# The order of expert output additions in the last attention stage of a four-layer model

**Profile.** How to read it: one execution, slowest core, us unless ns; L and a number is a source line. 1 busy time by engine, 2 the same in 40 slices (tenths; PEclk the granted TensorE clock), 3 DMA queues, 4 the chain that set the end, 5 groups by cost and what they waited for, 6 DMA issues and landing times. The chain is left out here.

```text
span 2004.2 us, 32861 instructions
## 1 busy us (share of the span) xinstructions
PE 1829.3 (91%) x9946; PEld 1012.3 (51%) x9946; DVE 1511.5 (75%) x4406; ACT 972.1 (49%) x2260; POOL 897.0 (45%) x1307
## 2 busy tenths in 40 slices
PE   6499997699989948987999999999999999999998
PEld 4233333455556633334566666644455555555543
DVE  6588886677747757997576677468877788888998
ACT  3267884476744415421577777633333333333332
POOL 1547771266623311111366677654544455434440
PEclk9689998799989969998899999999999999999999
DMA  8552224333530039911654555211313242432211
GB/s 285 143 126 39 38 23 76 110 104 85 128 89 22 22 92 179 200 49 51 179 169 150 154 162 159 87 62 45 96 61 97 90 129 83 138 103 77 63 32 29
DMA packets 240450, 201.86 MB, mean 101 GB/s; under 512 B 26868, under 2 KB 222874, under 8 KB 239640
## 3 DMA queue, kind: packets, MB, share of 16 engines
q1 hardware_dynamic: 222472, 171.36, 33.1%
q0 software_dynamic: 17376, 28.29, 5.3%
q10 hardware_dynamic: 432, 0.10, 0.0%
HBM read 116.80 MB, written 82.89 MB: 100 GB/s over the span
## 5 line engine op out<-in xcount | busy, mean ns | idle before, releaser
L2863 DVE SCALAR_TENSOR_TENSOR x<-f_m,f_gs,x 128x128 f32<-128x128 f32 x1024 | 353.3, 348 | 78.7 <-PE f_m L2688 52.7
L515 DVE TENSOR_REDUCE a_nmax<-a_s 128x1 f32<-128x512 f32 (+3 forms) x512 | 276.4, 585 | 80.4 <-PE a_s L321 26.5
L2236 POOL TENSOR_SCALAR a_lg<-a_lg,a_rinv 128x256 f32<-128x256 f32 (+1 forms) x256 | 225.3, 897 | 156.9 <-DVE a_rinv L2273 156.4
L2688 PE MATMUL f_m<-f_wo,f_oT 128*128 128x512 f32 x512 | 261.4, 595 | 1.8 <-DVE x L2863 1.0
L2636 POOL DMA_INDIRECT f_yg<-yslot,slot x160 | 151.6, 947 | 199.5 <-PE f_s L2722 98.1
L432 ACT ACTIVATE a_pT<-a_st 128x512 f32<-128x512 f32 (+3 forms) x512 | 226.9, 520 | 18.6 <-PE a_st L344 7.0
L318 PE MATMUL a_s<-t_kp,t_qp 96*128 96x512 bf16 (+3 forms) x512 | 163.7, 354 | 12.5 <-DVEq L499 12.0
L341 PE MATMUL a_st<-t_qp,t_kp 99*128 99x512 bf16 (+3 forms) x512 | 160.7, 349 | 2.2 <-ACT a_pT L432 1.5
L2816 ACT COPY f_pT<-f_t 128x512 f32<-128x512 f32 x128 | 75.2, 587 | 146.5 <-PE f_t L2730 121.4
L2863 DVE SCALAR_TENSOR_TENSOR f_val<-f_m,gate,f_val 128x128 f32<-128x128 f32 x336 | 113.4, 344 | 40.8 <-PE f_m L2688 27.1
L2688 PEld LDWEIGHTS f_m<-f_wo,f_oT 128*128 128x128 f32 x512 | 91.2, 190 | 97.9 <-issue 82.0
(11 more groups left out here) (429 smaller groups left out, 3816.7 us busy)
## 6 DMA issues: line engine op xcount, KB each, us to landing
a_band<-band SPq DMA_DIRECT2D x64, 512.0 KB, 4.3
band<-s_hole SPq DMA_DIRECT2D x16, 1032.0 KB
band<-a_rows SPq DMA_DIRECT2D x64, 256.0 KB, 3.7
yslot<-f_ys SPq DMA_DIRECT2D x45, 256.0 KB
f_xs<-spare_rows SPq DMA_DIRECT2D x9, 832.0 KB
w_gate_up<-f_wgu_in SPq DMA_DIRECT2D x4, 1536.0 KB, 14.7
t_qp<-parts SPq DMA_DIRECT2D x192, 32.0 KB
t_kp<-parts SPq DMA_DIRECT2D x192, 32.0 KB
```

The costliest lines, as they stand in the source:

```text
L515: v.tensor_reduce(nmax[:, h % 4, qt:qt + 1], s_ps[(b * H * QT + u) % R][:, 0:n], AX.X, ALU.max, negate=True)\
L2236: last = pool.tensor_scalar(lg[:, g % 2, half, p, c0:c0 + n], lg[:, g % 2, half, p, c0:c0 + n], rinv[:, g % 2, p, qt:qt + 1], None, ALU.mult)
L2688: pe.matmul(ps[:, :], left, w, start=True, stop=True).then_inc(full, 1)
L2863: ins = v.scalar_tensor_tensor(out, ps[:, e * P:(e + 1) * P], gate, out, ALU.mult, ALU.add)
```

**Old kernel.**

- time, median of 3 runs: 2006.86 us (2001.8 to 2008.41)
- profiled execution, its time: 2006.01 us
- profiled execution, its span: 2004.2 us
- TensorE (PE) busy: 1829.3 us, 91%
- VectorE (DVE) busy: 1511.5 us, 75%
- ScalarE (ACT) busy: 972.1 us, 49%
- additions to x, L2863: 1024, 353.3 us
- output products, L2688, two records each: 512 records, 261.4 us

**Computes.**

```python
q = jnp.einsum('bsd,hpd->bhsp', x, q_w.reshape(H, P, D))
k = jnp.einsum('bsd,hpd->bhsp', x, k_w.reshape(H, P, D))
xv = jnp.einsum('bsd,hedp->bshep', x, v_w.reshape(H, E, D, P))
v = jnp.einsum('bshep,bshe->bhsp', xv, gate_v)
att = jax.nn.softmax(jnp.einsum('bhqp,bhkp->bhqk', q, k) * SCALE, axis=-1)
ctx = jnp.einsum('bhqk,bhkp->bqhp', att, v)
weighted = ctx[:, :, :, None, :] * gate_o[..., None]
out = jnp.einsum('bshep,hepd->bsd', weighted, o_w.reshape(H, E, P, D))
```

**Change tried.** For the g whose output products all stand with score tiles that have no v product left (g = 10 to 30), each score tile gets one pair of two products of different token tiles, i and i + 2 for i = 0, 1, 4, 5, and an empty second pair. The last g has had such pairs before. The tiles u in question are 47 to 130.

```diff
     pairs[LAST] = [[("y", G - 1, i), ("y", G - 1, i + 2)] for i in (0, 1, 4, 5)]
+    for g in range(G - 1):
+        of = range(QT * (g + 1) + 3, QT * (g + 2) + 3)
+        if all(f[0] == "y" for u in of for pair in pairs[u] for f in pair):
+            for u, i in zip(of, (0, 1, 4, 5)):
+                pairs[u] = [[("y", g, i), ("y", g, i + 2)], []]
```

**After the run.** The kernel now needs 0.77% less time.

The changed kernel took 1990.95 us (median of 4 runs, 1986.36 to 1992.22) where the kernel before took 2006.1 us in the same comparison (4 runs): ratio 0.9923, 95% interval 0.9900 to 0.9946, so faster, by 11 to 20 us. The profiled execution took 1986.36 us, the quickest of the four, with a span of 1984.6 us; the one before took 2006.01 us.

A forecast was written before the change was run, and what follows sets the result against it. The prediction took TensorE as nearly full up to about 1880 us and VectorE as setting the pace behind it. Gains of 6 + 3.4 + 2 = 11 us at best, counted as 10, gave 1997 us, range 1992 to 2004.

The forecast's parts named there:

- What the first stretch loses: Among the expert fills, TensorE's waits for VectorE: 3.8 us ahead of query products plus 2 us of small waits, 6.
- TensorE "nearly full": Up to about 1880 us, where expert fills share TensorE, it has little idle time; only query-product waits are plain.
- The tail, from VectorE-bound to TensorE-bound: Behind 1880 us, a head-batch falls from VectorE's 16.91 us to TensorE's 16.34 us; six head-batches save 3.4 us.
- The end: At the last products, VectorE's backlog of additions goes; TensorE's work of about 19 us and last additions end 2 us earlier.
- The additions in turn: From score tile 47, additions 0.26 us apart, not 0.385; some 1 us for each of 84 tiles, little on the path.
- The cut from 11 to 10 us: Whole kernel: the terms sum to a gain of 11 us at best, of which 10 were counted on.
- The way to slower: Among the expert fills, TensorE waits 0.3 us per bank in 57 tiles, 17 us less 5: 2019 us; slower 0.06.

**Why the prediction came out too small, and its range missed.**

The main cause: the kernel became faster because VectorE no longer holds up TensorE in the last attention stage, and what it needed for that was the new order, more than the faster additions. With both output products of a score tile ahead of the turn and of the value products, but each product's additions in series, the kernel took 1992.07 us, beside 2002.93 us for the kernel before and 1990.39 us for the changed one in the same comparison. From score tile 47, where the change begins, to the end, the traces give 412.2 us before and 399.9 and 400.5 us after. Of these 12 us the order together with the choice of two token tiles gives 9.4 us (402.8 us), and adding in turn on top of them 2 to 3 us. The order alone, with both products of one token tile, gives 4.2 us, and its whole time shows that only just (2003.04 us beside 2008.54 us, ratio 0.9980, interval to 1.0000); the choice of two token tiles alone gives nothing (412.3 us). The parts don't add up because each needs the other: two token tiles break the chain of eight additions into two of four (2.92 us and not 3.04), and the time that this leaves VectorE helps only if the next product is there. Each of these parts comes from one trace, good to about 1.5 us in its first stretch.

- **What the first stretch loses (forecast 6 us, from tile 47 to 104, where the expert fills end).** Measured 6.0 and 5.4 us, so the size was right, and so was that TensorE's waits for VectorE would go: those ahead of the query product, 3.5 us beyond the usual gap in nine waits before, are at the usual gap after. What was to remove them, and the sense in which the new order was judged, was the step that failed, and the right size is in that part luck: it was said that TensorE's products stay the same and that the second one only moves ahead of the turn, and the move was weighed as a danger alone. It was what the gain rests on. Before the change VectorE waited 27.0 us in this stretch, in 15 waits, one per head-batch, for the output product that stood behind 3.44 us of value products (four of 0.86 us); it then ran late and gave its banks back late. With the order alone these waits are 3.1 us and the stretch takes 282.8 us; with the broken chain added, 280.6 us; with the additions in turn, 280.3 and 280.9 us, no further gain.
- **TensorE "nearly full".** This was right: the changed kernel's matmul records cover 279.72 us of the 280.30 us of the stretch. What was not seen is that VectorE, whose waits add up to only 28.2 us of 286.3, had 27.0 us of them forced on it by TensorE's own order. The page called Perfetto Trace Analysis of the Trainium skill (Identifying the Most-Contended Engine) warns that TensorE's matmul busy share is no good measure of how near it is to its limit; this case agrees, as the records covered 283.35 us of the stretch before the change, and so 3.6 of the 6.0 us that went had stood there as busy.
- **The tail, from VectorE-bound to TensorE-bound (forecast 3.4 us, 16.91 us to 16.34 us per head-batch).** Measured 3.4 us from tile 104 to 127 (97.6 to 94.2), and 16.35 us per head-batch between tiles 112 and 120. The forecast was right, but the broken chain, within the new order, does it too (94.3 us with the additions in series): 0.57 us per head-batch was all that was missing, and adding in turn gives 3.6 us, 0.89 us in each of four score tiles.
- **The end (forecast 2 us).** Measured 2.9 us (28.3 to 25.4 us from tile 127 to the end), so this term was too small by 0.9 us. This one is due to the additions in turn: in series it stays at 28.0 us. TensorE's work from the last score product on takes 20.2 us, where about 19 were forecast.
- **The additions in turn.** The spacing of 0.26 us was right (0.257 us). The saving of 84 us of VectorE's time was rounded up, as 84 score tiles at 0.89 us are 75 us, and that little of it lies on the path was right.
- **The cut from 11 to 10 us.** No row stood behind it. The terms as measured sum to 12.3 us, and the repeat of the changed kernel gave 12.5 us (ratio 0.9937).
- **The range, 1992 to 2004 us.** The forecast was 1997 us, and the median was 1990.95 us, 1 us outside the range. The 15 us of the first comparison are, by the traces, 12 us of the stage, and by the repeat's 12.5 us the other 3 are chance: the code ahead of the stage takes up to 10 us more or less from one execution to the next (1305.9 to 1316.3 us at the first score product in eight traces), and the three runs of before already lay 6.6 us apart. The lower bound left no room for that.
- **The way to slower (a pair of products holding two banks).** It didn't happen: after the change TensorE's weight loads for output products waited for VectorE's additions 16 times for 3.9 us in the whole stretch, 0.24 us each, their usual gap. The mechanism is real where the two products stand apart: with the additions in turn but the second product behind the turn, VectorE waited 77.6 us for products from tile 47 to 104 and the kernel took 2027.74 us.

**What to carry to other kernels.**

When two engines are nearly level, read which piece of the slower one's input stands behind a long burst on the other: one wait of 2 us at the same place in each round, 27 us in all, was worth 4.2 us here when it was removed alone, and additions that start a third closer together were worth 2 to 3 us on top of it and of a broken chain. Put all that the consumer needs for a round ahead of the producer's long burst before making the consumer faster. If work is to be done in turn over two buffers, make both together, since each holds its buffer until the pair is done: here the same additions in turn gave 1990.39 us with both products made together and 2027.74 us with the products apart.

**What the runs showed of the hardware.**

An addition of VectorE that waits for the instruction just before it starts 0.385 us after it, and one that waits for the instruction before that starts 0.257 us after its predecessor, with the same 0.35 us for each in the record: a chain of eight takes 3.04 us, two chains of four one after the other 2.92 us, and in turn 2.15 us. In the Trainium skill, the page VectorE: DVE Perf Modes (The DRAIN you can't avoid) says that a next operation that is not held starts earlier; the step of 0.257 us, shorter than the instruction's own 0.35 us, agrees. Of copies it says that the semaphore costs nothing extra; for these additions, all of which wait for one, a wait on the instruction just before costs 0.13 us more than a wait on the one before that, and the measurement decides.
